# DeepFM forward pass: four-tile bodies with seven single-row fields, Gram matrices by PE transposes, and a last tile in its own order

**Profile.** One profiled execution on the slowest core, in us unless ns is written; L12 is line 12 of the kernel. 1 busy time (PEld: TensorE's weight loads), 2 busy tenths in 40 slices (PEclk: granted clock), 3 DMA queues, 4 the chain that ended last, 5 costly groups with the idle time before them and its releaser, 6 DMA issues.

```text
span 6051.5 us, 100061 instructions
## 1 busy us (share of the span) xinstructions
PE 4496.3 (74%) x15952; PEld 2721.8 (45%) x15952; DVE 1781.0 (29%) x5145; ACT 4.1 (0%) x4; POOL 4547.5 (75%) x4804
## 2 busy tenths in 40 slices
PE   5777777777777777777777777777777777777777
PEld 3444444444444444444444444444444444444444
DVE  2332223232222222322322223222222222222222
ACT  0000000000000000000000000000000000000000
POOL 7777777777777777777777777777777777777775
PEclk8989888888888888888888888888888888888888
DMA  4222222212222222222222222222222222222221
GB/s 126 29 29 29 29 28 29 29 29 29 29 29 29 28 29 28 29 29 28 29 29 28 29 29 29 29 29 29 28 29 29 29 29 29 29 29 28 29 29 23
DMA packets 209283, 187.05 MB, mean 31 GB/s; under 512 B 126944, under 2 KB 130820, under 8 KB 208132
## 3 DMA queue, kind: packets, MB, share of 16 engines
q0 software_dynamic: 153600, 160.05, 16.7%
q10 hardware_dynamic: 26678, 9.53, 2.5%
q1 hardware_dynamic: 28366, 12.20, 2.4%
HBM read 181.21 MB, written 0.17 MB: 30 GB/s over the span
## 4 chain that ended last, share of the span: by engine, by line
POOL 70%; issue 24%; DMA 2%; PE 2%; ACTq 1%; DVE 1%; POOLq 1%; SPq 1%; DVEq 0%; ACT 0%
POOL rows L238 70%; DMA rows<-table,index 2%; ACTq L184 1%; PE x_ps L272 1%; PE h_ps L282 1%; DVE xT L363 0%; PE y_ps L299 0%; SPq L203 0%; DVE q_ps L369 0%; DMA hw_index<-hw_offset 0%; POOLq L254 0%; ACTq L179 0%; POOLq L255 0%; PE q_ps L284 0%; DMA rows<-hw_table 0%
## 5 line engine op out<-in xcount | busy, mean ns | idle before, releaser
L238 POOL DMA_INDIRECT rows<-table,index x4800 | 4547.3, 947 | 1471.1 <-issue 1456.1
L282 PE MATMUL h_ps<-w_sb,xT 128*128 128x465 f32 x5120 | 2824.2, 637 | 161.0 <-DVE xT L363 158.2
L284 PEld LDWEIGHTS q_ps<-wt_sb,xT 128*128 128x128 f32 x5120 | 1081.4, 211 | 1225.0 <-issue 1225.0
L363 DVE TENSOR_TENSOR xT<-x_ps,gate_sb 128x512 f32<-128x512 f32 x640 | 442.8, 692 | 3703.7 <-PE x_ps L272 3663.2
L272 PE MATMUL x_ps<-const_sb,rows 128*128 128x128 f32 x2560 | 488.7, 322 | 1357.7 <-DMA rows<-table,index 1288.5
L282 PEld LDWEIGHTS h_ps<-w_sb,xT 128*128 128x128 f32 x5120 | 913.8, 219 | 352.3 <-issue 165.0
L284 PE MATMUL q_ps<-wt_sb,xT 128*128 128x128 f32 x5120 | 1058.5, 291 | 0.0
L272 PEld LDWEIGHTS x_ps<-const_sb,rows 128*128 128x128 f32 x2560 | 325.1, 160 | 1446.3 <-DMA rows<-table,index 1376.0
L299 PE MATMUL y_ps<-w_sb,hT 100*128 100x400 f32 x2048 | 815.4, 546 | 1.6 <-DVE hT L414 1.6
L299 PEld LDWEIGHTS y_ps<-w_sb,hT 100*128 100x128 f32 x2048 | 408.1, 210 | 266.5 <-issue 73.3
L369 DVE SCALAR_TENSOR_TENSOR q_ps<-q_ps,rows 128x512 f32<-128x512 f32 x640 | 441.4, 690 | 1.6 <-PE q_ps L284 1.6
(11 more groups left out here) (46 smaller groups left out, 259.0 us busy)
## 6 DMA issues: line engine op xcount, KB each, us to landing
rows<-hw_table SPq DMA_DIRECT2D x12288, 0.3 KB
rows<-hw_table ACTq DMA_DIRECT2D x12288, 0.3 KB
rows<-table,index POOLq DMA_INDIRECT x4800, 3.4
w_sb<-w SPq DMA_DIRECT2D x5, 928.0 KB, 27.3
rx_sb<-rx SPq DMA_DIRECT2D x1, 2457.0 KB, 25.9
gated_wt<-gate_row ACTq DMA_DIRECT2D x1, 1280.0 KB, 7.3
bt_sb<-bt ACTq DMA_DIRECT2D x1, 1280.0 KB, 11.9
wt_sb<-wt SPq DMA_DIRECT2D x1, 1280.0 KB, 14.3
```

Of the source, the lines that this page charges most:

```text
L238: pool.indirect_dma_start(rows[:, slot, f // 2, f % 2 * EW:(f % 2 + 1) * EW], None, table, bass.IndirectOffsetOnAxis(ap=index[:, slot, f:f ...
L282: nc.tensor.matmul(h_ps[slot][:, 0:H2], xT[:, buf, j, :], w1_sb[:, k, :], start=(k == 0), stop=(k == PAIRS - 1))
L284: last = nc.tensor.matmul(q_ps[buf][:, j, :], xT[:, buf, j, :], wt_sb[:, k, :], start=True, stop=True)
L363: nc.vector.tensor_tensor(xT[:, buf, :, :], x_ps[buf][:, :, :], g, ALU.mult).then_inc(xT_ready, 1)
```

**Timings so far.**

- median of 3: 6040.2 us (6038.98 to 6040.35)
- the profiled execution's own time: 6053.27 us
- its span: 6051.5 us
- GpSimd busy: 4547.5 us, 75%
- TensorE matmul busy: 4496.3 us, 74%, mean granted clock 0.876
- TensorE weight load busy: 2721.8 us, 45%
- VectorE busy: 1781.0 us, 29%
- ScalarE busy: 4.1 us
- chain that ended last: GpSimd's gathers 70%, issue 24%, DMA 2%, TensorE 2%

**Computes.**

```python
idx = x + OFFSETS[None, :]                      # x: B x 39
sv = sigmoid(sparse_var * 15.0)
sv = where(sv > 0.001, sv, 0.0)
embed_x = emb_table[idx] * sv                   # table: 39*26000 x 64
trans = einsum('bfi,foi->bfo', embed_x, Wt) + bt
sum_f = trans.sum(axis=1)
fm = 0.5 * sum(sum_f * sum_f - (trans * trans).sum(axis=1), axis=-1, keepdims=True)
lin = lin_table[idx].sum(axis=1) + lin_bias
h = embed_x.reshape(B, -1)                      # B x 2496
for W, b, g, be in ((W1, ...), (W2, ...), (W3, ...)):
    h = relu((h @ W + b) * (BN_INV * g) + be)
mlp = h @ Wout + bout
return sigmoid(squeeze(lin + fm + mlp))
```

**Change tried.** Three things are changed. The loops of GpSimd, TensorE and the two row-fetching queues take four tiles to an iteration, of which one has one single-row field and three have two (before: one and two in turn); the staged addresses are split in two stages of two tiles, each reloaded as soon as its two tiles are fetched. The setup forms `Wt` times `Wt` on TensorE, gates it on one side, transposes it on TensorE and copies it out, and gets the sums over `bt` from two small matmuls, so that the broadcast of the gate row and of `bt` over the partitions and the 2560-column passes over them are gone; the field offsets come by a DMA of their own. The last tile has its own order on TensorE and VectorE, with nine matmuls whose result nothing reads ahead of each of its two hidden layers (six before the transposes, three after). The diff, cut to its core:

```diff
-REGS = 32
 SP_Q, ACT_Q = 0, 1
 HALF = P // 2
 HW_FIRST = F - 2
-HW_FIELDS = ((F - 1,), (F - 2, F - 1))
-HW_LIST = [(slot, f) for slot in range(2) for f in HW_FIELDS[slot]]
-HW_N = len(HW_LIST) * HALF
+HW_FIELDS = ((F - 1,), (F - 2, F - 1), (F - 2, F - 1), (F - 2, F - 1))
+BODY = len(HW_FIELDS)
+STAGES = 2
+PER_STAGE = BODY // STAGES
+STAGE_ROWS = HALF * max(sum(len(fs) for fs in HW_FIELDS[PER_STAGE * s:PER_STAGE * (s + 1)]) for s in range(STAGES))
+HW_N = 2 * STAGES * STAGE_ROWS
+REGS = 32
...
+WARM_AFFINE, WARM_RELU = 6, 3
...
-        def load_stage(eng, q, pair):
-
-            eng.dma_start(stage[q][0:1, :], hw_index[bass.ds(pair, 1), HW_N * q:HW_N * (q + 1)]).then_inc(stage_in[q], 16)
-
-        def fetch_block(eng, name, q, slot, n, b):
-
-            f = HW_FIELDS[slot][n]
-            at = HW_LIST.index((slot, f)) * HALF + b * REGS
-            regs = [eng.alloc_register(f"{name}_{slot}_{n}_{b}_{j}") for j in range(REGS)]
-            eng.load(regs, stage[q][0:1, at:at + REGS])
-            col = f % 2 * EW
-            for j in range(REGS):
-                p = q * HALF + b * REGS + j
-                first = eng.snap(regs[j], donate=True, min_val=0, max_val=HW_BYTES - ROW_BYTES)
-                eng.dma_start(rows[p:p + 1, slot, f // 2, col:col + EW].bitcast(U8),
-                              hw_bytes[bass.ds(first, ROW_BYTES)].unsqueeze(0)).then_inc(hw_rows_in[slot][n], 16)
-
-        def fetch_slot(eng, name, q, slot):
-
-            for n in range(len(HW_FIELDS[slot])):
-                for b in range(HALF // REGS):
-                    fetch_block(eng, name, q, slot, n, b)
+        def load_stage(eng, q, body, s):
+
+            at = (STAGES * q + s) * STAGE_ROWS
+            eng.dma_start(stage[q][s][0:1, :], hw_index[bass.ds(body, 1), at:at + STAGE_ROWS]).then_inc(stage_in[q][s], 16)
+
+        def fetch_tile(eng, name, q, u):
+
+            fs = HW_FIELDS[u]
+            n = HALF * len(fs)
+            blocks = -(-n // REGS)
+            for b in range(blocks):
+                js = range(n * b // blocks, n * (b + 1) // blocks)
+                at = stage_at(u) + js[0]
+                regs = [eng.alloc_register(f"{name}_{u}_{j}") for j in js]
+                eng.load(regs, stage[q][u // PER_STAGE][0:1, at:at + len(js)])
+                for j, reg in zip(js, regs):
+                    f, p = fs[j // HALF], q * HALF + j % HALF
+                    col = f % 2 * EW
+                    first = eng.snap(reg, donate=True, min_val=0, max_val=HW_BYTES - ROW_BYTES)
+                    eng.dma_start(rows[p:p + 1, u % 2, f // 2, col:col + EW].bitcast(U8),
+                                  hw_bytes[bass.ds(first, ROW_BYTES)].unsqueeze(0)).then_inc(hw_rows_in[u], 16)
+
+        def fetch_bodies(eng, name, q):
+
+            for s in range(STAGES):
+                load_stage(eng, q, 0, s)
+            with eng.Fori(0, BODIES) as i:
+                for s in range(STAGES):
+
+                    eng.wait_ge(stage_in[q][s], i * 16 + 16)
+                    eng.sem_inc(fetches_begun, 1)
+                    for u in range(PER_STAGE * s, PER_STAGE * (s + 1)):
+
+                        eng.wait_ge(gather_ready, i * (BODY * CHUNKS) + (u + 1) * CHUNKS)
+                        eng.sem_inc(fetches_begun, 1)
+                        fetch_tile(eng, name, q, u)
+                    load_stage(eng, q, i + 1, s)
+            for s in range(STAGES):
+                eng.wait_ge(stage_in[q][s], 16 * (BODIES + 1))
...
+            fetch_bodies(sp, "sp", SP_Q)
...
-
-
-            pool.wait_ge(first_index, 1)
-            for slot in range(2):
-                for c in range(CHUNKS):
-                    gather(slot, c)
-
-            with pool.Fori(0, TILES // 2 - 1) as i:
-                for slot in range(2):
+                    ).then_inc(landed, 16)
+
+            with pool.Fori(0, BODIES) as i:
+                for u in range(BODY):
                     for c in range(CHUNKS):
 
 
-                        pool.wait_ge(gather_ready, i * (2 * CHUNKS) + slot * CHUNKS + c + 1)
+                        pool.wait_ge(gather_ready, i * (BODY * CHUNKS) + (u * CHUNKS + c + 1))
                         pool.sem_inc(gathers_begun, 1)
-                        gather(slot, c)
+                        gather(u, c)
...
         def _(pe):
-            def transpose_rows(t, uses, slot, c):
-
-
-                n = len(fields_of(c))
+            def transpose_rows(body, u, c):
+
+
+                slot = u % 2
                 if c == CHUNKS - 1:
-                    n -= len(HW_FIELDS[slot])
-                    for landed in hw_rows_in[slot]:
-                        pe.wait_ge(landed, uses * (16 * P))
-                pe.wait_ge(rows_in[slot][c], uses * (16 * n))
+                    pe.wait_ge(hw_rows_in[u], (body + 1) * (16 * P * len(HW_FIELDS[u])))
+                    pe.wait_ge(last_rows_in[u], (body + 1) * (16 * (len(fields_of(c)) - len(HW_FIELDS[u]))))
+                else:
+                    pe.wait_ge(rows_in[slot][c], body * (16 * CF * BODY // 2) + (u // 2 + 1) * (16 * CF))
...
+            def warm(n):
+
+                for _ in range(n):
+                    nc.tensor.matmul(x_ps[0][:, 0, :], identity, identity, start=True, stop=True)
+
+            def last_tile(body, u):
+
+                t, slot = body * BODY + u, u % 2
+                transpose_rows(body, u, 0)
+                multiply(t, slot, 0)
+                transpose_z(t - 1, 0)
+                transpose_rows(body, u, 1)
+                hidden(t - 1, 0)
+                multiply(t, slot, 1)
+                transpose_rows(body, u, 2)
+                transpose_z(t - 1, 1)
+                multiply(t, slot, 2)
+                hidden(t - 1, 1)
+                transpose_rows(body, u, 3)
+                multiply(t, slot, 3)
+                transpose_rows(body, u, 4)
+                multiply(t, slot, 4)
+                warm(WARM_AFFINE)
+                transpose_z(t, 0)
+                warm(WARM_RELU)
+                hidden(t, 0)
+                warm(WARM_AFFINE)
+                transpose_z(t, 1)
+                warm(WARM_RELU)
+                hidden(t, 1)
...
+                pe.wait_ge(wt_in, 32)
                 for c in range(CHUNKS):
                     for j in range(CP):
                         k = CP * c + j
-                        nc.tensor.matmul(banks[c][:, j, :], wt_sb[:, k, :], gated_wt[:, P * k:P * (k + 1)],
-                                         start=True, stop=True)
+                        nc.tensor.matmul(gram_banks[c][:, j, :], wt_sb[:, k, :], wt_sb[:, k, :], start=True, stop=True)
                         last = nc.tensor.matmul(zT_ps[:, 0, k:k + 1], wt_sb[:, k, :], bt_col_sb[:, k:k + 1],
                                                 start=True, stop=True)
                 last.then_inc(gram_done, 1)
-
-            pe.wait_ge(wt_in, 32)
-            pe.wait_ge(gated_ready, 1)
+                pe.wait_ge(bt_ready, 3)
+                nc.tensor.matmul(zT_ps[:, 1, 0:E], ones[:, :], bt_by_o[:, :], start=True, stop=True)
+                nc.tensor.matmul(zT_ps[:, 2, 0:1], ones[:, :], bt_norm[:, :], start=True, stop=True).then_inc(gram_done, 1)
+                for c in range(CHUNKS):
+                    pe.wait_ge(gram_gated, c + 1)
+                    for j in range(CP):
+                        last = nc.tensor.transpose(gram_banks[c][:, j, :], gated_gram[:, CP * c + j, :], identity)
+                    last.then_inc(gram_transposed, 1)
+
+            pe.wait_ge(const_in, 16)
             gram()
-            pe.wait_ge(const_in, 16)
             pe.wait_ge(pads_zeroed, 1)
             for c in range(CHUNKS):
-                transpose_rows(0, 1, 0, c)
+                transpose_rows(0, 0, c)
                 if c == 0:
                     pe.wait_ge(gram_ready, 1 + CHUNKS)
                 pe.wait_ge(w1_in[c], 16)
                 multiply(0, 0, c, first=True)
             pe.wait_ge(w23_in, 32)
-            with pe.Fori(0, PAIR_LOOPS) as i:
-                tile(i * 2 + 1, 1, i + 1)
-                tile(i * 2 + 2, 0, i + 2)
-            tile(TILES - 1, 1, TILES // 2)
-            for layer in range(2):
-                transpose_z(TILES - 1, layer)
-                hidden(TILES - 1, layer)
+            with pe.Fori(0, BODIES - 1) as i:
+                for u in range(1, BODY):
+                    tile(i, u)
+                tile(i + 1, 0)
+            for u in range(1, BODY - 1):
+                tile(BODIES - 1, u)
+            last_tile(BODIES - 1, BODY - 1)
...
+            def last_tile(t, slot):
+
+                scale_x(t, slot, 0)
+                leave(t - 1, 1 - slot, CHUNKS - 1)
+                affine_1(t - 1, 1 - slot)
+                relu(t - 1, 0)
+                scale_x(t, slot, 1)
+                leave(t, slot, 0)
+                affine_2(t - 1)
+                scale_x(t, slot, 2)
+                leave(t, slot, 1)
+                relu(t - 1, 1)
+                scale_x(t, slot, 3)
```

(211 more changed lines are left out.)

11 lines of the change are left out of this document (3 added, 8 removed).

**Effect.** Run time went up by 1.8%.

The changed kernel takes 6146.2 us (median of 5, 6145.3 to 6148.1) beside 6039.2 us before (median of 5): 107 us slower, ratio 1.0177 with a 95% interval of 1.0162 to 1.0192. The forecast was 5988 us.

What follows compares the result with a forecast made beforehand. GpSimd's indirect gathers were taken to bound the kernel: 40 us from removed gathers, 4 from setup and 8 from the end sum to 52 us saved, giving 5988 us, with 5978 to 6003 holding 8 times in 10.

Steps and rivals of the forecast that it cites:

- a field costs 24.8 us, seven cost 174, the queues stay under 186 by 7%: Row-fetching queues, per four-tile body: seven single-row fields take 174 us, under the 186 us of the gathers.
- The stretch of 83.63 us: SyncE's time for three fields in the kernel before, including one 9.3 us slot wait; basis for 24.8 us a field.
- slack of 12 us: Per four-tile body: the two queues' fetches at 174 us against the gathers' 186 us, so gathers still bound.
- the queues' late start: Start of the kernel: the rest of the new setup was taken to lie beside the gathers and cost nothing.
- the 51 us forecast: Whole kernel: the predicted gain down to 5988 us, whose terms the prediction summed as 40 + 4 + 8 = 52 us.
- The strongest way to the other side: Queues set the pace: 83.63 us all issue work, 195 us a body, near 6260 us; slower by over 0.2% given 0.05.
- 32 gathers at 1.25 us are 40 us: GpSimd's path: 149 gathers a body instead of 150 remove 32 gathers, saving 40 us.
- Setup and end: Setup: gathers no longer lengthened, about 4 us; end: held clock 5.6 us plus earlier last hidden layer about 3, counted 8.
- two lengthened gathers: Setup: gathers of 3.20 and 2.95 us instead of 0.95 beside removed VectorE passes; about 4 us back.

**Why the prediction was wrong.**

**Main cause.** The change turns one gather in 150 into 128 one-row DMAs on two queues, and from there on these fetches set the pace, not the gathers. With the seventh field's fetches left out, and the gathers as few as in the changed kernel, it took 5985.6 us; with them 6146.2 us. The limit is the DMA side that both queues share. It carried out 4.72 fetches a microsecond beside the gathers, 896 in a body (the four tiles of one iteration) of 189.7 us in the median, and about 29 were in flight on each queue, issued but their packet not yet begun. Leaving 16 of 448 fetches out of SyncE's queue alone and out of ScalarE's alone gave the same time, 6059.0 and 6059.2 us, and with SyncE's left out ScalarE's untouched queue needed 187.2 us a body and not 189.7. Which part of the DMA side is the limit is not shown.

**The ledger of the 160.6 us**, of which the profiled executions show 6143.2 - 5985.9 = 157.3. The changed kernel's fetches begin at 50.9 us and end at 6108.2 us, 32 bodies of 189.3 us on the mean; its end follows 35.0 us later. Without the seventh fetch the gathers begin at 4.5 us and their last one at 5960.6 us, 32 bodies of 186.1 us, and the end follows 25.3 us later. The pace gives 6057.3 - 5956.1 = 101 us. The later start gives 46 us: the queues wait for the index table to go out to memory and back, which SyncE's queue issues only at 29.15 us, behind the loads of weights, and which takes 17.7 us. This is hidden as long as the gathers bound the kernel. The end gives 10 us: the last fetch needed 9.05 us to land, where a gather takes 2.5, and while TensorE waited 7.64 us for it the granted clock fell, so that the last chunk's work, from the landing to the end of the first layer's products, took 9.1 us and not 5.9, most of it at a granted clock of 0.50 (1.2 GHz) and not of 1.00 (2.4 GHz).

**Step that failed: "a field costs 24.8 us, seven cost 174, the queues stay under 186 by 7%".** The stretch of 83.63 us, which it divided by three after taking a wait of 9.3 us off, begins with the first DMA of an iteration. It leaves out the load of registers ahead of that DMA and the loop's branch, 5.0 us in the changed kernel's timeline, and the 2.5 us around a reload of the staged addresses in the middle of a body. It was also SyncE's stretch, and ScalarE's queue is the slower one: the mean issue before was 242 ns there and 231 on SyncE, 11 ns over 448 fetches, which is 4.9 us. ScalarE's first body of the changed kernel, with few fetches piled up, shows what seven fields cost. The profile's timeline of its queue:

```profile
50.92 76.30 ACTq L206 DMA_DIRECT2D rows<-hw_table  x192
127.40 0.23 ACTq L190 DMA_DIRECT2D stage<-hw_index  x1
130.12 101.09 ACTq L206 DMA_DIRECT2D rows<-hw_table  x256
231.37 0.23 ACTq L190 DMA_DIRECT2D stage<-hw_index  x1
236.68 74.74 ACTq L206 DMA_DIRECT2D rows<-hw_table  x192
```

It is 236.68 - 50.92 = 185.8 us, not 174, and 173.4 + 5.0 + 2.5 + 4.9 comes to the same. The forecast's slack of 12 us was 0.3 us. The forecast also put the queues' late start at nothing: with so little slack they cannot make up the 46 us.

**Step that was missing: the DMA side.** The forecast priced what a queue needs to issue and nothing of what the DMA engines need to carry out. In the kernel before, each queue waited 8 to 10 us for a free slot and 4 to 5 us for its staged addresses in nearly every iteration, which let a pile drain, and 2 fetches were in flight in the median. In the changed kernel, where ScalarE's queue has no waits left, the pile grew from 7 in the median of the first body to 29 in the third, and ScalarE's mean issue from 241 to 253 ns in the fourth, until a body took 190 us. The gathers take part in it. In the first window of the changed kernel below they run; in the second they have ended but for the last one's packets (packets, MB, share of 16 engines; two packets to a fetch, the row and its semaphore):

```profile
q0 software_dynamic: 5024, 5.24, 17.0%
q10 hardware_dynamic: 948, 0.13, 4.2%
q1 hardware_dynamic: 946, 0.13, 3.9%
```

```profile
q1 hardware_dynamic: 277, 0.04, 3.5%
q10 hardware_dynamic: 273, 0.04, 3.4%
q0 software_dynamic: 52, 0.05, 0.9%
```

The first is 200 us, (948 + 946) / 2 / 200 = 4.7 fetches a microsecond. The second is 50 us, (277 + 273) / 2 / 50 = 5.5, with about 25 still in flight on each queue. With 85 of 149 gathers left in a body the pile vanished in the profiled execution, to 2 in flight, and a body took 185.6 us. That execution took 6016.2 us beside 6039 before, so even without the pile the instructions and the late start left less than half of the 51 us forecast. The median of that kernel was 6054.7 us, and its longer executions were not profiled.

The Trainium skill, page "DMA: Bandwidth & Descriptors", section "Issuing engines are not separate DMA queues", states that DMAs started from the scalar, sync or gpsimd engine run on the same 16 DMA engines and interleave there. The two relieved kernels agree: the time did not depend on which queue lost its 16 fetches. The same page, section "Why a DMA increments its semaphore by 16 and not by 1", says that a DMA of SyncE or ScalarE which is not split uses the lowest-numbered engine. By that rule the one-row fetches of both queues would share a single engine, which each gather crosses as well. The trace agrees that a fetch is not split: it has one 260-byte packet, where a gather has 16 of 2080 bytes. Packets of this size from one queue overlap in under 3% of cases. But the trace does not name the engine, and 27% of SyncE's overlap one of ScalarE's, so the single engine is not shown here.

**The strongest way to the other side** was named and had the right place: queues that set the pace. Its condition was that 83.63 us were all issue work, 195 us a body and 6260 us. The measured 190 us a body lies between that and the 186 of the gathers. Its price was a little low by its own terms, as 9 us in each of 32 bodies on top of 5988 are 6276, and it left out the late start. It was given a chance of 0.05, on a slack of 7% that rested on one row of one queue.

**Steps that held.** 32 gathers at 1.25 us are 40 us: between six and seven fields, with the seventh not fetched, the time fell from 6025.9 to 5985.6 us. Setup and end were forecast at 4 + 8 = 12 us: with six fields in a body and the rest of the change kept, the kernel took 6025.9 us, 13.1 us less than before. The end gave 8.2 us of that: from the last gather's start the kernel before needed 33.5 us and this one 25.3 us, with the last layers at 2.95 and 2.97 us instead of 5.72 and 5.29. The granted clock in those stretches was 0.50 before, which is 1.2 GHz, after TensorE had waited for VectorE, and with the extra matmuls in place of these waits it stayed at 1.00, 2.4 GHz. The stretches of the kernel before and of the one with six fields (busy time of each engine, granted clock, DMA share, GB/s):

```profile
6035.00:6040.00 5.00, 3.71 (x9) 1.68 (x7) 1.16 (x2) 0.00 (x0) 0.00 (x0) 0.50 0.00 0
6040.00:6045.00 5.00, 4.22 (x8) 2.17 (x7) 0.69 (x1) 0.00 (x0) 0.00 (x0) 0.50 0.00 0
```

```profile
6008.00:6013.00 5.00, 4.40 (x28) 3.29 (x27) 2.96 (x9) 0.00 (x0) 0.00 (x0) 1.00 0.00 0
6013.00:6018.00 5.00, 4.89 (x30) 3.69 (x29) 1.85 (x3) 0.00 (x0) 0.00 (x0) 1.00 0.00 0
```

That leaves 4.9 us for the setup, forecast at 4. The forecast counted two lengthened gathers there, of 3.20 and 2.95 us, and overlooked a third in the kernel before:

```profile
24.36 2.62 POOL L238 DMA_INDIRECT rows<-table,index  x1 [0.30 <-issue]
```

The three are 5.9 us longer than gathers of 0.95. They are gone; the longest gather of the setup in the kernel with six fields took 1.14 us. The Trainium skill, page "SBUF — State Buffer", section "SBUF: two separate sides", says that GpSimd and VectorE share a pair of ports, and that a VectorE operation with two inputs in SBUF and a GpSimd operation that reads SBUF block each other there for a whole instruction. The trace agrees: VectorE's three passes over 2560 columns with two such inputs ended at 23.24, 26.17 and 49.44 us, and the three gathers each ended about 0.8 us after one of them, at 24.05, 26.98 and 50.27 us, while beside the reduction over 2560 columns, with one input, gathers took 0.95 us.

**What to carry to other kernels.**

Before work moves from a bottleneck to an engine or queue "with slack", take the slack from one whole period of that queue, branches and register loads included, and from the slowest of the queues, not from a stretch between its first and last DMA. Count what is in flight as well: a queue whose waits vanish may find the next limit on the DMA side, and a chain of waits that names the issuing queue does not say so. A resource that starts 46 us late costs those 46 us as soon as it becomes the bottleneck.

**What was not expected of the hardware.**

- One-row DMAs of 260 bytes from two queues were carried out at 4.7 a microsecond together beside the gathers, and at 5.5 after them, while the DMA engines' mean busy share over the span was about 25%. The share of 16 engines hides such a limit.
- A queue held at most 35 such DMAs in flight. With some 29 in flight ScalarE's mean issue of a body grew only from 241 to at most 254 ns, and to 259 with 16 of its own fetches left out, so the pile shows as slightly longer issues and not as a wait.
- The same packets took 4.3% of the engines' time on each queue when piled up and 0.9 to 1.1% when not, with part of the gathers left out; beside all gathers and with 2 in flight it was 2.2 to 2.5%, for six fields. The time of packets on a queue's line of the page is a sign of the pile, not of the bytes.
- A gather that started during a VectorE pass with two inputs in SBUF ended only 0.8 us after that pass, for passes of 1.4 us as for those of 2.8. Beside the longer passes that made gathers of 2.62 to 3.20 us out of 0.95.
